# Attention and mixture-of-experts block on one core: score units in blocks of four, small tasks in the units' banks, and the four heads of a maxima stage on four row tiles

## The chip, the cores and the metric

The kernel runs on one core of one Trainium2 chip. A core has a matrix engine (TensorE, "PE" in the profile, with its weight loads listed apart as "PEld"), a vector engine (VectorE, "DVE"), an activation engine (ScalarE, "ACT"), a general engine (GpSimd, "POOL") and a queue that issues most DMAs (SyncE, "SP"). The metric is the device time of one launch in microseconds (us). SBUF is the on-chip memory, PSUM the eight result banks of TensorE, each 512 float32 columns wide on 128 partitions.

## The reference

```python
# x: (8, 256, 128) tokens, ctx: (8, 512, 128); 16 heads of width 8; 16 experts of width 256, top 4
x = x + tanh(g_xattn) * mha(Q=layernorm(x), K=ctx, V=ctx, mask)      # scores (256 x 512) per head and batch
    # scores = q k^T / sqrt(8), masked, softmax over the 512 keys, times v, then Wo
x = x + tanh(g_ffn) * experts(layernorm(x))
    # router softmax -> top 4 of 16, weights renormalised
    # out = sum over 16 experts of (gelu(h W1 + b1) W2 + b2) * weight
```

All in float32. The mask of this case keeps every key.

## The kernel before

The kernel has two parts. The attention goes through 8 batches; the mixture of experts follows and takes the last 210 us or so. The change touches the attention alone, and the few instructions at the seam.

The softmax needs the largest score of each query and head ahead of the exponentials. So the attention has two streams of scores.

- **Maxima scores** (`scores`, L1026): queries on the partitions, keys on the columns. For each batch, head group g (4 of them), half of the queries (2) and head i in the group (4), one matmul of 512 columns writes one of the three banks `sc`. Its stationary operand is `q_stack`, where the four heads of a group are stacked on the partitions, 32 rows each (8 selector rows and three runs of 8 rows that hold the high and low parts of q). Its moving operand is `k_pad`, where head i has numbers only in its own 32 rows, and zeros elsewhere. VectorE then takes a row maximum of the bank (`row_max`, L720): one instruction for each of 256 such matmuls.
- **Score units** (`scores_t`, L1041): keys on the partitions. A unit is one head and two key tiles, two matmuls of 256 columns into one of three banks `st`, and one exponential on ScalarE (`exp`, L546). There are 32 units in a batch, 256 in all. The minus maximum enters through `q_shift`, the stacked queries with the maxima added to their selector rows.

After every four units comes the work with the exponentials: `values` (L1057) multiplies them with v for one key tile. Its four matmuls write the partitions 0 to 31, 32 to 63 and so on of bank 6, on four column tiles of the array. Every eight units need four such stages, and they are spread: the stages of key tiles 0 and 1 stand behind units 6 and 7 of eight, those of tiles 2 and 3 behind units 2 and 3 of the next eight.

The maxima run 20 units ahead of the units (`LEAD = 20`). After 16 row maxima `minus_max` (L730) writes the negated maxima as a high and a low part with four VectorE instructions, `transpose_max` transposes them on TensorE, and `shift` (L745) adds them into `q_shift`, which the next 16 units read. The projections, the transposes, the output projection and the router logits of neighbouring batches are 13 small **tasks** in a batch, placed by hand at given units (`attention`, L1071). All tasks pass through bank 7 one after another: `passing` waits until the task before has been read out.

The order on every engine is written out by hand. TensorE's is the loop in `attention`, VectorE's and ScalarE's are the loops that call `row_max` and `exp`. An engine takes its instructions in that order, so whatever waits on it holds back all that stands behind it.

## Time and profile before

| what | us |
|---|---|
| median of 3 runs (lowest, highest) | 514.95 (514.76, 516.3) |
| the profiled execution, its own time | 515.58 |
| its span, first to last instruction | 513.5 |
| first unit of the attention starts at | 36.9 |
| last unit of the attention starts at | 297.9 |

| engine | busy us | share of the span |
|---|---|---|
| TensorE matmuls | 470.2 | 92% |
| VectorE | 406.2 | 79% |
| ScalarE | 323.8 | 63% |
| GpSimd | 169.5 | 33% |

Busy shares are averages over the whole span, over two parts with different limits. The start to start distance of the instructions on TensorE says more than their durations do, since its instructions overlap: a matmul of 512 columns is listed with some 0.40 us, and the next one starts 0.24 us after it.

### The profile page before, as it was taken

To read this page: it belongs to the slowest core of one execution; us is meant where nothing else is said; L and a number is where in the kernel's file an instruction comes from. 1 tells how busy PE (TensorE), PEld (TensorE's weight loads), DVE (VectorE), ACT (ScalarE), POOL (GpSimd) and SP (SyncE) were. 2 spreads that over 40 slices of the span, in tenths; PEclk is the share of its full clock that TensorE was granted. 3 is DMA by queue.
4 is the path that set the end of the run, shared out by engine and by line. 5 is a ranking of instruction groups with operands and counts; after the bars stand their busy time and mean duration, and the time that the engine had idled before them with its cause. 6 is when DMAs were issued, how large, how long until landed. Compare 5 with 4: busy or idle time off the path is not lost.

```text
span 513.5 us, 8273 instructions
## 1 busy us (share of the span) xinstructions
PE 470.2 (92%) x2908; PEld 320.0 (62%) x2908; DVE 406.2 (79%) x684; ACT 323.8 (63%) x481; POOL 169.5 (33%) x267
## 2 busy tenths in 40 slices
PE   4499899999999999999999895779999999999994
PEld 3156456566566656666656564548777777777783
DVE  6298788778787797777877535768999999999995
ACT  2407465666666666667666753628777777777772
POOL 6210440815626336254040327200422342222200
PEclk9759899999999999999999999889999999999999
DMA  7696062441433514323120050041233222234202
GB/s 246 199 250 158 12 194 63 114 124 57 118 104 104 140 57 117 100 90 108 42 63 1 1 146 23 1 157 42 99 142 119 104 103 102 102 134 151 106 1 85
DMA packets 34474, 52.38 MB, mean 102 GB/s; under 512 B 9104, under 2 KB 20768, under 8 KB 32704
## 3 DMA queue, kind: packets, MB, share of 16 engines
q1 hardware_dynamic: 33040, 51.04, 32.4%
q10 hardware_dynamic: 1392, 0.80, 0.6%
q8 instruction: 25, 0.41, 0.3%
q14 instruction: 17, 0.14, 0.1%
HBM read 41.20 MB, written 11.40 MB: 102 GB/s over the span
## 4 chain that ended last, share of the span: by engine, by line
PE 73%; DVE 14%; issue 7%; POOL 3%; ACT 2%; DMA 0%; ACTq 0%; DVEq 0%; POOLq 0%
PE banks L1166 14%; PE banks L1053 13%; PE banks L1067 11%; PE banks L1038 10%; PE banks L1153 5%; PE banks L1154 5%; PE banks L1155 5%; DVE maxes L726 4%; DVE k_pad L900 2%; DVE probs L896 2%; PE banks L978 2%; DVE neg_m L741 1%; PE banks L971 1%; PE banks L963 1%; PE banks L1012 1%
## 5 line engine op out<-in xcount | busy, mean ns | idle before, releaser
L726 DVE TENSOR_REDUCE maxes<-banks 128x1 f32<-128x512 f32 x256 | 166.6, 685 | 41.6 <-PE banks L1038 40.8
L553 ACT ACTIVATE probs<-banks 128x512 f32<-128x512 f32 x256 | 143.4, 598 | 85.3 <-PE banks L1053 84.9
L1053 PE MATMUL banks<-q_shift,k_pad 128*128 128x256 f32 x512 | 120.2, 319 | 0.2 <-DVE q_shift L750 0.2
L1053 PEld LDWEIGHTS banks<-q_shift,k_pad 128*128 128x128 f32 x512 | 84.5, 191 | 42.3 <-ACT probs L553 23.9
L1038 PE MATMUL banks<-k_pad,q_stack 128*128 128x512 f32 x256 | 106.3, 428 | 4.0 <-DVE maxes L726 2.1
L1166 PE MATMUL banks<-k_pad,w_hi 128*128 128x512 f32 x256 | 93.3, 406 | 9.4 <-DVE k_pad L900 8.7
L896 DVE TENSOR_TENSOR probs<-probs,v_one 128x1024 f32<-128x1024 f32 x64 | 81.3, 1272 | 15.8 <-ACT probs L633 7.7
L900 DVE TENSOR_TENSOR k_pad<-probs,k_pad 128x1024 fp32r<-128x1024 f32 x63 | 89.3, 1418 | 0.6 <-ACT k_pad L639 0.4
L633 ACT ACTIVATE probs<-banks,b 128x1024 f32<-128x1024 f32 x64 | 71.6, 1119 | 27.8 <-PE banks L1155 27.7
L639 ACT ACTIVATE k_pad<-probs 128x1024 fp32r<-128x1024 f32 x64 | 67.9, 1062 | 24.6 <-PE banks L1166 20.8
L1067 PE MATMUL banks<-probs,v_one 128*32 128x256 f32 x1024 | 82.1, 393 | 0.0
L1166 PEld LDWEIGHTS banks<-k_pad,w_hi 128*128 128x128 f32 x256 | 48.5, 189 | 25.9 <-DVE k_pad L900 13.9
L1038 PEld LDWEIGHTS banks<-k_pad,q_stack 128*128 128x128 f32 x256 | 50.7, 199 | 9.5 <-issue 5.0
L447 POOL TENSOR_SCALAR w_hi<-w_raw 128x512 fp32r<-128x512 f32 x16 | 17.7, 1109 | 108.4 <-DMA w_raw<-in_experts 77.9
L1153 PE MATMUL banks<-h_lo,w_hi 128*128 128x512 f32 x128 | 52.0, 406 | 0.0
L1154 PE MATMUL banks<-h_hi,w_lo 128*128 128x512 f32 x128 | 51.7, 404 | 0.0
L1155 PE MATMUL banks<-h_hi,w_hi 128*128 128x512 f32 x128 | 51.4, 402 | 0.0
L1166 PE MATMUL banks<-k_pad,w_lo 128*128 128x512 f32 x128 | 51.0, 399 | 0.0
L1067 PEld LDWEIGHTS banks<-probs,v_one 128*32 128x32 f32 x1024 | 20.3, 108 | 31.2 <-issue 29.7
L449 POOL TENSOR_TENSOR w_lo<-w_raw,w_hi 128x512 fp32r<-128x512 f32 x16 | 30.8, 1926 | 1.3
L374 POOL TENSOR_SCALAR maskq<-maskq_u 128x1024 bf16<-128x1024 uint8 x8 | 8.4, 1044 | 65.0 <-issue 42.3
L1153 PEld LDWEIGHTS banks<-h_lo,w_hi 128*128 128x128 f32 x128 | 24.8, 194 | 7.0 <-issue 1.2
(126 smaller groups left out, 438.9 us busy)
## 6 DMA issues: line engine op xcount, KB each, us to landing
v_one<-expert_weights SPq DMA_DIRECT2D x12, 1024.0 KB, 4.6
k_pad<-k_rows SPq DMA_DIRECT2D x128, 64.0 KB, 1.9
k_rows<-k_hi SPq DMA_DIRECT2D x16, 256.0 KB, 3.1
q_stack<-q_rows SPq DMA_DIRECT2D x32, 128.0 KB, 2.8
w_raw<-in_experts SPq DMA_DIRECT2D x16, 256.0 KB, 4.9
v_one<-expert_weights SPq DMA_DIRECT2D x8, 512.0 KB, 5.2
ctx_t<-in_ctx_t SPq DMA_DIRECT2D x8, 256.0 KB, 2.7
k_rows<-k_lo SPq DMA_DIRECT2D x8, 256.0 KB, 3.0
```

Source lines behind the costliest of these rows:

```text
L553: act.activation(probs[:, kt:kt + 2, i, :], st[u % 3].rearrange("p (k q) -> p k q", k=2), ACT.Exp, scale=SCALE).then_inc(exp_done, 1)
L633: act.activation(gel[k % 2], hid[k % 2].rearrange("p a c -> p (a c)"), ACT.Gelu, bias=b1[:, e, k % 2:k % 2 + 1]).then_inc(gelu_ok, 1)
L726: dve.tensor_reduce(maxes[:, b % 2, qt, g, i:i + 1], sc[n % 3], AX_X, ALU.max).then_inc(max_done, 1)
L896: dve.tensor_tensor(gw[k % 2], gel[k % 2], weights, ALU.mult).then_inc(gw_ok, 1)
L900: dve.tensor_tensor(g_lo[:, v % 2, :], gw[v % 2], g_hi[:, v % 2, :].bitcast(F32), ALU.subtract).then_inc(g_lo_ok, 1)
L1038: pe.matmul(sc[n % 3], q_stack[:, b % 2, g, qt * P:(qt + 1) * P], k_pad[s][:, i, :], start=not masked, stop=True).then_inc(sc_full, 1)
L1053: last = pe.matmul(st[u % 3][:, s * NQ:(s + 1) * NQ], k_pad[u // 8 % KBUFS][:, i, (kt + s) * P:(kt + s + 1) * P], q_shift[:, u // 16 % 2, ...
L1067: last = pe.matmul(ov[R * i:R * (i + 1), :], v_one[:, b % 2, kt, HG * i + g, :], probs[:, kt, i, :], start=kt == 0, stop=kt == KT - 1)
L1153: pe.matmul(hid[k % 2][:, c, :], w_hi[:, n, w], h_lo[:, h], start=True, stop=False)
L1154: pe.matmul(hid[k % 2][:, c, :], w_lo[:, n, w], h_hi[:, h], start=False, stop=False)
L1155: last = pe.matmul(hid[k % 2][:, c, :], w_hi[:, n, w], h_hi[:, h], start=False, stop=True)
L1166: last = pe.matmul(out, wt[:, n, w], gt[:, k % 2, g], start=False, stop=True, skip_group_check=True)
```

## The change

What it does:

- **Blocks.** Four units form a block, 64 in all, 8 in a batch. TensorE issues in every block: four units, then two `values` stages, then up to two tasks, then the maxima scores of a block five ahead (`LEAD = 5`).
- **Quads on row tiles.** The maxima scores of the four heads of a block are one group: four matmuls of 512 columns into the four banks 0 to 3, each with only its own 32 partitions of `q_stack` and `k_pad` as operands, so on one of four row tiles of the array. One semaphore increment stands behind the last. The next group waits until the maxima of the one before have been taken.
- **One maximum for four heads.** `row_max` reads the four banks with one VectorE instruction (64 instead of 256 instructions).
- **Tasks in the units' banks.** Bank 7 now holds what the values stages write. The tasks take turns with the units in banks 4, 5 and 6: unit or task n takes bank n mod 3 of one common list and waits until number n - 3 of it has been read out.
- **Minus maximum.** The second selector row is -1 instead of 1, and `minus_max` is two instructions instead of four.
- **Task places.** They are assigned by block (`passing`). On GpSimd the halves of k and q come earlier in a batch, on SP the stores of q too. The router logits of batch 6 move behind the attention.

```diff
+BLOCKS = UNITS // HG
-LEAD = 20
+LEAD = 5
...
-        sc = [banks[:, n, :] for n in (0, 1, 2)]
-        st = [banks[:, n, :] for n in (3, 4, 5)]
-        ov = banks[:, 6, 0:NQ]
+        sc = banks[:, 0:4, :]
+        st = [banks[:, n, :] for n in (4, 5, 6)]
+        ov = banks[:, 7, 0:NQ]
...
+        def passing(b, kk):
+            for_act = {0: ("xn_t", b + 2), 1: ("k", b + 2), 2: ("q", b + 2), 3: ("attn_t", b - 1), 4: ("x1_t", b - 2),
+                       7: ("v", b + 1)}
+            for_dve = {1: ("heads_t0", b - 1), 2: ("heads_t1", b - 1), 3: ("max_t", 2 * b + 1), 4: ("wo", b - 1),
+                       6: ("logits", b - 2), 7: ("max_t", 2 * b + 2)}
...
-            def row_max(n):
+            def row_max(s):
-                dve.wait_ge(sc_full, n + 1)
-                dve.tensor_reduce(maxes[:, b % 2, qt, g, i:i + 1], sc[n % 3], AX_X, ALU.max).then_inc(max_done, 1)
+                dve.wait_ge(sc_full, s + 1)
+                dve.tensor_reduce(maxes[:, b % 2, qt, g, :], sc, AX_X, ALU.max).then_inc(max_done, 1)
...
+            def next_bank(task, b):
+                n = place[task, b]
+                if n >= 3:
+                    pe.wait_ge(*taken(*ORDER[n - 3]))
+                return st[n % 3]
...
-                wait(pe, max_done, n - 2)
-                pe.matmul(sc[n % 3], q_stack[:, b % 2, g, qt * P:(qt + 1) * P], k_pad[s][:, i, :],
-                          start=not masked, stop=True).then_inc(sc_full, 1)
+                wait(pe, max_done, s)
+                for i in range(HG):
+                    tile = slice(R * i, R * (i + 1))
+                    last = pe.matmul(sc[:, i, :], q_stack[tile, b % 2, g, qt * P:(qt + 1) * P], k_pad[s // 2 % KBUFS][tile, i, :],
+                                     start=not masked, stop=True)
+                last.then_inc(sc_full, 1)
...
+                for k in range(B * BLOCKS):
+                    for j in range(HG):
+                        scores_t(HG * k + j, masked)
+                    if k % 2:
+                        values(k // 2, 0)
+                        values(k // 2, 1)
+                    elif k:
+                        values(k // 2 - 1, 2)
+                        values(k // 2 - 1, 3)
+                    for task in passing(k // BLOCKS, k % BLOCKS):
...
+                    if k + LEAD < B * BLOCKS:
+                        scores(k + LEAD, masked)
```

On TensorE, in the middle of a batch, this stood before, with the maxima scores at L1038, the units at L1053 and the values stages at L1067:

```order
L1053 MATMUL banks<-q_shift,k_pad 128x256 [waits exp_done]
L1053 MATMUL banks<-q_shift,k_pad 128x256
L1038 MATMUL banks<-k_pad,q_stack 128x512 [waits max_done]
L1067 MATMUL banks<-probs,v_one 32x256 [waits exp_done]
L1067 MATMUL banks<-probs,v_one 32x256 x3
L1053 MATMUL banks<-q_shift,k_pad 128x256 [waits exp_done]
L1053 MATMUL banks<-q_shift,k_pad 128x256
L1038 MATMUL banks<-k_pad,q_stack 128x512 [waits max_done,ld_k2]
L1053 MATMUL banks<-q_shift,k_pad 128x256 [waits exp_done]
L1053 MATMUL banks<-q_shift,k_pad 128x256
L1038 MATMUL banks<-k_pad,q_stack 128x512 [waits max_done]
```

A maxima score stood behind every unit, and a wait for an exponential ahead of every unit. On TensorE now, in block 5 of a batch, which has no task, with the maxima scores at L1037:

```order
L1037 MATMUL banks<-k_pad,q_stack 128x512 [waits max_done,ld_k4]
L1037 MATMUL banks<-k_pad,q_stack 128x512 x3
L1053 MATMUL banks<-q_shift,k_pad 128x256 [waits exp_done]
L1053 MATMUL banks<-q_shift,k_pad 128x256
L1053 MATMUL banks<-q_shift,k_pad 128x256 [waits exp_done]
L1053 MATMUL banks<-q_shift,k_pad 128x256
L1053 MATMUL banks<-q_shift,k_pad 128x256 [waits exp_done]
L1053 MATMUL banks<-q_shift,k_pad 128x256
L1053 MATMUL banks<-q_shift,k_pad 128x256 [waits exp_done]
L1053 MATMUL banks<-q_shift,k_pad 128x256
L1067 MATMUL banks<-probs,v_one 32x256 [waits exp_done]
L1067 MATMUL banks<-probs,v_one 32x256 x3
```

The four units stand one behind another, and the fourth waits for the exponential of the first. On VectorE, around one pair of negated maxima, this stood before:

```order
L726 TENSOR_REDUCE maxes<-banks 128x1 [waits sc_full] x2
L737 TENSOR_SCALAR neg_m<-maxes 128x2x4 [waits mt_full,max_done]
L737 TENSOR_SCALAR neg_m<-maxes 128x2x4
L741 SCALAR_TENSOR_TENSOR neg_m<-maxes,neg_m 128x2x4 [waits negm_hi]
L741 SCALAR_TENSOR_TENSOR neg_m<-maxes,neg_m 128x2x4
L726 TENSOR_REDUCE maxes<-banks 128x1 [waits sc_full,xbo_ok]
L726 TENSOR_REDUCE maxes<-banks 128x1 [waits sc_full] x2
L750 TENSOR_TENSOR q_shift<-banks,q_stack 128x512 [waits st_full,mt_full]
```

and this stands there now:

```order
L726 TENSOR_REDUCE maxes<-banks 128x4 [waits sc_full]
L736 TENSOR_SCALAR neg_m<-maxes 128x2x2x4 [waits mt_full,max_done]
L738 TENSOR_TENSOR neg_m<-maxes,neg_m 128x2x2x4 [waits negm_hi]
L745 TENSOR_TENSOR q_shift<-banks,q_stack 128x512 [waits st_full,mt_full]
L726 TENSOR_REDUCE maxes<-banks 128x4 [waits sc_full,xbo_ok]
L763 SCALAR_TENSOR_TENSOR x<-banks,tgates,x_bo 128x256 [waits x1t_full,ln2_done,xbo_ok,wo_full]
L697 BN_STATS stats<-x 128x6 [waits x1_ok]
L697 BN_STATS stats<-x 128x6
L726 TENSOR_REDUCE maxes<-banks 128x4 [waits sc_full]
```

The addition into `q_shift` follows the negated maxima directly, with no maxima between them, and the residual (L763) and its statistics stand between two whole maxima.

## Rows read from the trace of the kernel before

**Rows 1.** The page: the chain that ended last, by engine.
```profile
PE 73%; DVE 14%; issue 7%; POOL 3%; ACT 2%; DMA 0%; ACTq 0%; DVEq 0%; POOLq 0%
```
**Rows 2.** Busy by stretch: us, PE, PEld, DVE, ACT, POOL busy (instructions), PEclk, DMA share, GB/s.
```profile
26.00:40.00 14.00, 13.35 (x34) 7.69 (x34) 13.70 (x27) 2.00 (x4) 2.09 (x2) 0.55 0.97 247
150.00:180.00 30.00, 29.20 (x234) 18.21 (x234) 23.07 (x47) 19.47 (x40) 15.63 (x31) 1.00 0.39 106
315.00:320.00 5.00, 1.62 (x7) 1.25 (x6) 0.75 (x1) 0.10 (x1) 3.19 (x7) 0.86 0.00 0
```
**Rows 3.** Timeline of PE, batch 3: start us, us, line, operation, count [idle before <-releaser].
```profile
155.34 1.02 PE L967 MATMUL banks<-ctx_t,wqkvo 128*128 128x512 f32 x2
...
160.03 0.40 PE L1053 MATMUL banks<-q_shift,k_pad 128*128 128x256 f32 x2
160.27 0.40 PE L1038 MATMUL banks<-k_pad,q_stack 128*128 128x512 f32 x1
...
160.96 0.39 PE L1038 MATMUL banks<-k_pad,q_stack 128*128 128x512 f32 x1
161.28 0.64 PE L1067 MATMUL banks<-probs,v_one 128*32 128x256 f32 x8
161.85 0.51 PE L1053 MATMUL banks<-q_shift,k_pad 128*128 128x256 f32 x2
162.19 0.40 PE L1038 MATMUL banks<-k_pad,q_stack 128*128 128x512 f32 x1
162.52 0.64 PE L1067 MATMUL banks<-probs,v_one 128*32 128x256 f32 x8
...
168.16 0.41 PE L1012 MATMUL banks<-ident,neg_m 128*128 128x128 f32 x2 [0.51 <-DVE neg_m L741]
168.33 0.48 PE L1053 MATMUL banks<-q_shift,k_pad 128*128 128x256 f32 x2
...
184.87 0.41 PE L1012 MATMUL banks<-ident,neg_m 128*128 128x128 f32 x2 [0.30 <-DVE neg_m L741]
...
188.99 1.02 PE L967 MATMUL banks<-ctx_t,wqkvo 128*128 128x512 f32 x2
```
**Rows 4.** Timeline of PE: the router logits, four loads with 16 columns behind each.
```profile
175.09 0.62 PE L1005 MATMUL banks<-rw,xn_t 128*128 128x16 f32 x4
175.56 0.48 PE L1053 MATMUL banks<-q_shift,k_pad 128*128 128x256 f32 x2
```
**Rows 5.** Timeline of PE at the end of the attention.
```profile
287.83 0.98 PE L1053 MATMUL banks<-q_shift,k_pad 128*128 128x256 f32 x6
...
290.31 0.97 PE L1053 MATMUL banks<-q_shift,k_pad 128*128 128x256 f32 x6
...
292.92 0.41 PE L997 MATMUL banks<-ident,xn 128*128 128x128 f32 x2 [1.07 <-POOL xn L433]
...
300.44 1.07 PE L1067 MATMUL banks<-probs,v_one 128*32 128x256 f32 x16
```
**Rows 6.** Timeline of ACT: the exponential of the unit at 161.85.
```profile
162.39 0.60 ACT L553 ACTIVATE probs<-banks 128x512 f32<-128x512 f32 x1 [0.30 <-PE banks L1053]
```
**Rows 7.** Timeline of DVE: first maxima, statistics of x in batch 0, a residual.
```profile
24.80 9.66 DVE L726 TENSOR_REDUCE maxes<-banks 128x1 f32<-128x512 f32 x16 [1.83 <-PE banks L1038]
...
36.15 0.68 DVE L750 TENSOR_TENSOR q_shift<-banks,q_stack 128x512 fp32r<-128x512 f32 x1
...
51.52 2.41 DVE L671 BATCH_NORM_STATS2 stats<-x_sb 128x6 f32<-128x128 f32 x12
...
57.05 3.07 DVE L726 TENSOR_REDUCE maxes<-banks 128x1 f32<-128x512 f32 x5
...
188.24 0.48 DVE L768 SCALAR_TENSOR_TENSOR x<-banks,tgates,x_bo 128x256 f32<-128x256 f32 x1 [0.52 <-PE banks L990]
```
**Rows 8.** Timeline of PE: the first unit, and the wait behind those statistics.
```profile
36.89 0.80 PE L1053 MATMUL banks<-q_shift,k_pad 128*128 128x256 f32 x2 [0.18 <-DVE q_shift L750]
...
57.88 0.47 PE L1038 MATMUL banks<-k_pad,q_stack 128*128 128x512 f32 x1 [2.08 <-DVE maxes L726]
```

More of the change, by code:

```diff
@@ new lines, in build @@
+        ORDER = [("max_t", 0)]
+        for k in range(B * BLOCKS):
+            ORDER += [("unit", HG * k + j) for j in range(HG)] + [p for p in passing(k // BLOCKS, k % BLOCKS) if p]
+        place = {item: n for n, item in enumerate(ORDER)}
+        def bank_of(task, b):
+            early = {("k", 0): 3, ("k", 1): 4, ("v", 0): 5, ("q", 0): 6, ("q", 1): 6, ("xn_t", 0): 7, ("xn_t", 1): 7}
+            late = {("logits", B - 2): 5, ("heads_t0", B - 1): 6, ("heads_t1", B - 1): 7, ("attn_t", B - 1): 6,
+                    ("wo", B - 1): 7, ("x1_t", B - 1): 6, ("logits", B - 1): 7}
+            if (task, b) in place:
+                return st[place[task, b] % 3]
+            return banks[:, early.get((task, b), late.get((task, b))), :]
@@ new lines, in _ @@
+            minus_max(0)
+            shift(0)
+            for k in range(B * BLOCKS):
+                b, kk = k // BLOCKS, k % BLOCKS
+                n = k + LEAD - 1
+                if n < B * BLOCKS:
+                    row_max(n)
+                    if n % 4 == 3:
+                        minus_max(n // 4)
+                task, at = passing(b, kk)[1] or ("", 0)
+                if task.startswith("heads_t"):
+                    normalise(at, int(task[-1]))
+                if task == "max_t":
+                    shift(at)
+                if task == "wo":
+                    residual(at)
+                    x1_statistics(at, 0)
+                    if b == B - 1:
+                        for step in range(1, 4):
+                            x1_statistics(at, step)
+                if task == "logits":
+                    logits_out(at)
+                if 0 < b < B - 1 and kk == 5:
+                    x1_statistics(b - 1, 1)
+                    x1_statistics(b - 1, 2)
+                if 0 < b < B - 1 and kk == 6:
+                    x1_statistics(b - 1, 3)
+                if b == 0 and kk == 1:
+                    dve.wait_ge(ld_x, 16)
+                    x_statistics(slice(2 * QT, TT), 4 * QT + 11)
+                if b == B - 1 and kk == 4:
+                    router(0)
@@ L891, in weigh @@
+            weights_out(0, [banks[:, 2, :], banks[:, 3, :]])
             def weigh(v, k, weights):
@@ L905, in first_weigh @@
                 weigh(v, k, cw_first[e])
+            logits_out(B - 2)
             normalise(B - 1, 0)
```

256 lines of the change are left out of this document (82 added, 174 removed).

## The prediction

> **What bounds the kernel now.** I read the chain that ended last first. It has 73% of the span on TensorE and 14% on VectorE [rows 1]. The busy times by stretch agree: between 150 and 180 us TensorE is busy for 29.20 of 30 us, VectorE for 23.07, ScalarE for 19.47, at a granted clock of 1.00 [rows 2]. So in the attention every tenth of a microsecond taken from TensorE's row counts, and one added costs as much, until VectorE's 23 of 30 are passed. The timeline then gives the pitch, start to start. One batch repeats after 188.99 - 155.34 = 33.65 us. In plain flow a unit takes 160.27 - 160.03 = 0.24, and a maxima score has as many columns, so 0.24 too. A values stage, a unit behind it and a score come to 162.52 - 161.28 = 1.24. In it the stage is 0.57 (161.28 to 161.85), the unit 0.34 and the score 0.33 [rows 3]. So going into and out of the column tiles costs 0.09 ahead (the array empties) and 0.10 behind (the weight load is not covered), 0.19 together. Four units, four scores and two stages are 4 x 0.48 + 2 x (1.24 - 0.48) = 3.44. A batch has eight times that, 27.5; the 6.1 left are its tasks and two waits.
>
> **The new block on TensorE, without a task.** It starts on weights that nothing covers, so the units start at 0, 0.34 and 0.58. The fourth needs the bank of the first. The exponential of a unit starts 162.39 - 161.85 = 0.54 after it and takes 0.60 [rows 3, 6], and the hand-over to TensorE takes 36.89 - 36.83 = 0.06 [rows 7, 8]. The fourth unit starts at 1.21 in place of 0.82. This stall of 0.4 is new: before, the third unit after another started 1.4 later (3 x 0.48), more than the 1.21. Its load is uncovered too, and the array empties behind it: 0.24 + 0.10 + 0.09 brings the first values stage to 1.64. Two stages in one go cost 0.57 + (1.07 - 0.64) = 1.00 [rows 3, 5]: to 2.64.
>
> **The quad is what the trace does not show.** If the four heads run at the same time, it costs one score's columns, 0.24, the first load 0.10, the emptying 0.09 and 0.02 for issue: 0.45. For it speaks the values stage: eight matmuls of 256 columns that would take 8 x 0.12 = 0.96 in single file at the units' rate take 0.57 [rows 3]; that is on column tiles. Below, with the load hidden: 0.33. If the weight loads go one behind another: four loads with only 16 columns behind each took 175.56 - 175.09 = 0.47, so 0.12 each [rows 4], and the quad costs 0.45 + 3 x 0.12 = 0.80. If the matmuls go in single file: 4 x 0.24 + 0.19 = 1.15, and with each load uncovered 4 x 0.34 + 0.09 = 1.45. I take 0.45, since the values stage is the nearest row with tiles at work together. The ends 0.33 and 1.45 go into the range.
>
> The Trainium skill, page "TensorE: Matmul & The Clock Gate", section "Measured speedup vs the span model", gives 3.07 times for four row tiles of K=32, N=512. By it the columns would cost 4 x 0.24 / 3.07 = 0.31 in place of 0.24 and the sum would be 4 us longer, an estimate. No run before shows it. The same page, "LDWEIGHTS (loading the stationary operand)", has the rule that a load's time follows its columns and not its rows, a load of 32 x 128 as long as one of 128 x 128. This speaks against the change: the four loads of a quad would stay as long as they were. Whether they overlap is rival B below.
>
> With 0.45 the block ends at 3.09, against 3.44: -0.35 in each of 59 blocks with a quad, **-20.6**.
>
> **What stands against it,** by the same rows:
> - Tasks keep their length, but now stand between the values stages and the quad, so the array has to empty once more, 0.10 in some 50 blocks: **+5.0**.
> - The waits of TensorE for the negated maxima, 0.51 and 0.30 in a batch [rows 3], go, since the four small VectorE instructions become two and no longer stand in a row of score units: seven batches, **-5.7**.
> - But the shift now comes last before the units that need it. From the issue of the maxima's transposes, 0.41 until they are out, 0.68 for the addition, 0.07 for the hand-over is 1.16; TensorE has 0.17 + 0.09 + 0.45 = 0.71 of work in between [rows 3, 7]. 15 waits of 0.45: **+6.8**.
> - One maximum over four banks: 16 small ones take 9.66, 0.604 each [rows 7], so four take 2.42, less three fixed parts. I take 2.25. It fits in the block of 3.1 and in what goes on between two quads (the bank group is single now). In block 4 of a batch the residual (0.48, [rows 7]) and two statistics instructions, which I count as that again, stand ahead of the next maximum, and the following quad waits some 0.3: six batches, **+1.8**.
> - Batch 0: the statistics of x hold VectorE for 57.05 - 51.52 = 5.5 [rows 7]. Before, TensorE waited 2.08 for it [rows 8]. Now 5.5 + 2 x 2.25 = 10.0 stand against two blocks, 6.2: a wait of 3.8, **+1.7**.
> - Start: the four first quads take turns with their maxima. 24.80 + 4 x 2.25 + 3 x 1.0 (a quad at the clock of 0.55 that this stretch has [rows 2], and its hand-overs) is 36.8, and 1.8 for negation, transposes and shift give 38.6 against 36.89 for the first unit [rows 8]: **+1.7**. TensorE idles most of that time, so I let the higher clock come later, with twice the time for some 3 us: **+1.5**.
> - The last five blocks have no quad: 2.64 against 290.31 - 287.83 = 2.48 [rows 5]: **+0.8**. The wait of 1.07 for the normalised x1 there [rows 5] goes, as that task has been moved on by a block and a half: **-1.0**.
>
> ScalarE has 4 x 0.60 and some 0.6 of copies in a block, below 3.1, so it adds only the stall counted. SP and GpSimd move work earlier in the batch, the halves and the stores of k and q; the keys that they feed are wanted a batch later, so nothing, and it would cost at most the landing of a load. The sum is -7.7. The profiled execution took 515.58, so 507.9 by it, and **507.3** against the median 514.95, 0.63 lower.
>
> **Rivals.**
> - A, the forecast: 0.52. Its own range is 501 to 514.
> - B, the four weight loads of a quad pass one at a time: the quad is 0.80, and 59 x 0.35 = +20.6 gives 528, slower. For it: the 0.12 per load of [rows 4], full-width loads like these; against: the eight narrow loads of a values stage finish inside its 0.57 with the columns. It decides from a quad of 0.45 + 7.7 / 59 = 0.58 on, as from there the gain is gone. The rule on loads named above would lead here if nothing overlapped. 0.22.
> - C, the change doesn't do what it says: the row tiles don't run together. 1.15 to 1.45 a quad, +41 to +59: 548 to 566. Nothing in the trace excludes it, as no two row tiles stand there. 0.10.
> - D, TensorE's stalls bring the lower clock back inside the attention, as around 315 to 320, where it was busy for 1.62 of 5 us and the clock mean was 0.86 [rows 2]. Twice the TensorE time (some 2.2) for a fifth of the blocks is +28: 535. Against: the new block keeps TensorE at work for over 80%. 0.05.
> - E, better than my sum: the load is hidden (0.33 a quad, -7), or the shift waits (6.8) overlap with the fourth unit's stall: 500 or somewhat less. 0.11.
>
> **The numbers.** A measurement of this kernel can tell about 0.3%, 1.5 us, from no change. Faster by more needs below 513.4: 0.83 of A and all of E, 0.54. Within: 0.09 of A and a little of B, 0.07. Slower: the rest of A, nearly all of B, C and D, 0.39. The range 499 to 531 leaves out C, most of D and the lower part of E. A's own is 501 to 514.
>
> **What would show it.** In the timeline of the changed kernel, in a block without a task: the distance from the start of the quad to the next unit (0.45, or 0.80 for B, 1.15 or more for C); four units with a gap of about 0.6 ahead of the fourth, with the exponential as the releaser; 1.00 for the two stages. The blocks should repeat at 3.1, the batches at 31.7 to 32. VectorE's maximum should take about 2.3. Waits of some 0.45 for `q_shift` should stand ahead of units 0 and 16 of a batch. The first unit should start at 38.6. The part of the experts, from the last unit on, should keep its length. A quad above 0.58, or TensorE waiting for `maxes` in every block, would make the prediction wrong.

## The result: 3 us faster, where 7.6 were forecast

| kernel | median us | lowest to highest | ratio to before, 95% interval |
|---|---|---|---|
| before | 514.86 (20 runs) | 512.93 to 517.24 | |
| after | 511.88 (20 runs) | 510.21 to 515.65 | 0.9946 (0.9928 to 0.9963) |
| after, run again beside the last experiments | 512.13 (10 runs) | 508.88 to 516.07 | 0.9945 (0.9914 to 0.9976) |

The sign was right and the size was not: 507.3 was forecast. The profiled execution of after took 515.56 us, 3.7 above its median, with a span of 513.5, as long as before's. The profile of the second row of after has a span of 510.1, 2.0 under its median. Below, the two are set side by side where the difference matters.

The page of after: the chain that ended last, by engine and by line, and groups of the maxima and of the quads' weight loads (line, engine, operation, tiles, count | busy us, mean ns | idle before them, what ended it).

```profile
PE 44%; DVE 37%; ACT 7%; issue 7%; POOL 2%; DVEq 1%; DMA 0%; ACTq 0%; POOLq 0%
DVE k_pad L893 14%; PE banks L1053 11%; PE banks L1067 11%; DVE probs L889 9%; ACT probs L563 6%; DVE maxes L726 6%; PE banks L1037 4%; PE banks L1144 4%; DVE q_shift L745 2%; PE banks L975 2%; PE banks L968 1%; PE banks L1133 1%; PE banks L1131 1%; PE banks L1132 1%; PE banks L960 1%
...
L726 DVE TENSOR_REDUCE maxes<-banks 128x4 f32<-128x2048 f32 x64 | 146.3, 2285 | 23.9 <-PE banks L1037 23.8
L1037 PEld LDWEIGHTS banks<-k_pad,q_stack 32*128 32x128 f32 x256 | 13.2, 192 | 28.2 <-issue 18.3
```

TensorE's matmuls are busy for 446.7 us, 23.5 less than before. Its share of the chain has gone from 73% [rows 1] to 44%, but most of that says nothing about the change: 23% of the span now goes to two VectorE lines of the experts (L893 and L889; the same two had 2% each before), and the change doesn't touch the experts. In that part the chain runs along TensorE in before's profile and along VectorE in both of after's, at nearly the same length (206.1 and 206.5 us). In the attention alone, from 70 to 265 us, the units, the values stages and the maxima scores of TensorE have 50% of the chain, where they had 72%; the exponentials have 12%, the maxima 8% and the shift 5%. So TensorE no longer sets the pace alone: it now waits, in small pieces, for work that comes back from the other two.

The middle of the attention in after, TensorE's timeline (start us, us, line, operation, tiles, count, and in brackets the idle time before it and what ended it):

```profile
161.55 0.97 PE L1053 MATMUL banks<-q_shift,k_pad 128*128 128x256 f32 x6
162.74 0.50 PE L1053 MATMUL banks<-q_shift,k_pad 128*128 128x256 f32 x2 [0.21 <-ACT probs L563]
163.18 1.07 PE L1067 MATMUL banks<-probs,v_one 128*32 128x256 f32 x16
164.18 0.62 PE L1002 MATMUL banks<-rw,xn_t 128*128 128x16 f32 x4
164.72 0.51 PE L1037 MATMUL banks<-k_pad,q_stack 32*128 32x512 f32 x4
165.16 0.98 PE L1053 MATMUL banks<-q_shift,k_pad 128*128 128x256 f32 x6
...
168.79 0.38 PE L1009 MATMUL banks<-ident,neg_m 128*128 128x128 f32 x2
169.10 0.51 PE L1037 MATMUL banks<-k_pad,q_stack 32*128 32x512 f32 x4
169.95 0.97 PE L1053 MATMUL banks<-q_shift,k_pad 128*128 128x256 f32 x6 [0.35 <-DVE q_shift L745]
...
172.58 0.44 PE L955 MATMUL banks<-ident,xn 128*128 128x128 f32 x2
172.95 0.51 PE L1037 MATMUL banks<-k_pad,q_stack 32*128 32x512 f32 x4
...
176.01 1.12 PE L964 MATMUL banks<-ctx_t,wqkvo 128*128 128x512 f32 x2
...
184.70 0.44 PE L981 MATMUL banks<-ident,attn 128*128 128x128 f32 x2
185.25 0.41 PE L1009 MATMUL banks<-ident,neg_m 128*128 128x128 f32 x2
...
192.16 1.07 PE L1067 MATMUL banks<-probs,v_one 128*32 128x256 f32 x16
193.55 0.51 PE L1037 MATMUL banks<-k_pad,q_stack 32*128 32x512 f32 x4 [0.32 <-DVE maxes L726]
...
208.45 1.12 PE L964 MATMUL banks<-ctx_t,wqkvo 128*128 128x512 f32 x2
```

and VectorE's second instruction for the negated maxima in the same stretch:

```profile
184.78 0.32 DVE L738 TENSOR_TENSOR neg_m<-maxes,neg_m 128x16 f32<-128x16 f32 x1
```

What is to be seen, always start to start:

- The quad takes 165.16 - 164.72 = 0.44. The four heads do run together.
- The fourth unit starts 1.19 after the first, held for 0.21 by ScalarE. The pair of values stages takes 1.00. A block without a task is 1.19 + 0.44 + 1.00 + 0.44 = 3.07, against 3.44 worked out for before.
- Ahead of the units behind a new shift stand 0.85 in place of 0.44: a wait of 0.41, twice in a batch. Ahead of the quad at 193.55 stand 1.39 in place of 1.00: a wait of 0.39 for the maxima, once in a batch.
- A batch repeats after 208.45 - 176.01 = 32.44, where it was 33.65 before [rows 3]. By the forecast's terms it would be 31.94: 33.65 - 0.35 x 8 - 0.81 + 0.10 x 7 + 0.90 + 0.30.
- The tasks have grown. The two transposes of the negated maxima took 168.33 - 168.16 = 0.17 until the next instruction before [rows 3] and take 169.10 - 168.79 = 0.31 now.
- In block 3 of a batch a wait for the negated maxima is left, though the profile marks none there. From the attention's transposes (L981) to those of the negated maxima (L1009) 185.25 - 184.70 = 0.55 go by. VectorE ends the negated maxima at 185.10, and the weight load of L1009 starts at 185.21. Where they have long been ready, in a kernel shown further down, the same two steps are 0.27 apart. So about 0.28 is the wait.

The prediction gives its sum as -7.7. Its terms, as it prints them, add up to -8.0 (-27.3 and +19.3), so by them the time would be 507.0 and not 507.3; the table goes by the terms.

Where the time went, stretch by stretch. The marks are the first unit of batches 1 and 7, and VectorE's last residual, on which the rest of the program hangs (for before, then after; in after's second profile they stand at 72.42, 264.18 and 303.64):

```profile
71.25 0.50 PE L1053 MATMUL banks<-q_shift,k_pad 128*128 128x256 f32 x2
...
269.87 0.51 PE L1053 MATMUL banks<-q_shift,k_pad 128*128 128x256 f32 x2
...
307.37 0.48 DVE L768 SCALAR_TENSOR_TENSOR x<-banks,tgates,x_bo 128x256 f32<-128x256 f32 x1 [1.52 <-PE banks L990]
```

```profile
73.66 0.98 PE L1053 MATMUL banks<-q_shift,k_pad 128*128 128x256 f32 x6 [0.35 <-DVE q_shift L745]
...
265.47 0.98 PE L1053 MATMUL banks<-q_shift,k_pad 128*128 128x256 f32 x6 [0.35 <-DVE q_shift L745]
...
305.03 0.48 DVE L763 SCALAR_TENSOR_TENSOR x<-banks,tgates,x_bo 128x256 f32<-128x256 f32 x1 [0.82 <-PE banks L987]
```

| change of length, us | by the forecast's terms | after | after, run again |
|---|---|---|---|
| up to the first unit of batch 1 | +2.9 | +2.4 | +1.2 |
| batches 1 to 6 | -10.3 | -6.8 | -6.9 |
| from there to the last residual | -0.6 | +2.1 | +2.0 |
| from there to the end | 0 | +2.3 | +0.3 |
| sum | -8.0 | 0.0 | -3.4 |

The last row but one explains the two profiles: between 310 and 345 us the granted clock was 0.85 before, 0.76 in the profile of after and 0.85 in that of its second run. That is the execution, not the change. Two errors are left, and both hold in both profiles: 3.4 to 3.5 us in the steady batches and 2.6 to 2.7 in the last one. Some 0.5 to 1.7 came back at the start.

The last batch, in after (TensorE, then VectorE, then a window with us, PE, PEld, DVE, ACT and POOL busy, the granted clock, the DMA share, GB/s):

```profile
289.25 0.72 PE L1053 MATMUL banks<-q_shift,k_pad 128*128 128x256 f32 x4
292.02 0.74 PE L1053 MATMUL banks<-q_shift,k_pad 128*128 128x256 f32 x4 [2.05 <-DVE logits L769]
...
291.79 0.18 DVE L769 TENSOR_TENSOR logits<-banks,rows 128x32 f32<-128x32 f32 x1
...
294.00:296.00 2.00, 2.00 (x14) 1.54 (x11) 0.02 (x1) 0.66 (x2) 0.40 (x1) 0.50 0.00 0
```

The router logits of batch 5 lie in one of the three banks of the units. VectorE reads them out only behind its whole first router chain (L791 to L814, 285.44 to 291.8), and the third unit after them needs the bank. TensorE stands still for 2.05. Behind the stall the granted clock is lower for some microseconds: 0.84 from 292 to 294, 0.50 from 294 to 296 and 0.81 from 296 to 298. Before, the tasks had a bank of their own and no unit waited for a read-out.

### The profile page after: what moved, and what is told of

It is laid out like the page before. It is cut to its first block, busy times and chain, and to the rows that moved or that the text cites. A ratio compares the mean times of both kernels' runs of the same rounds, so it can differ in the third digit from the quotient of the medians.

```text
span 513.5 us, 8046 instructions
## 1 busy us (share of the span) xinstructions
PE 446.7 (87%) x2908; PEld 303.1 (59%) x2908; DVE 381.7 (74%) x460; ACT 317.5 (62%) x481; POOL 169.0 (33%) x267
## 4 chain that ended last, share of the span: by engine, by line
PE 44%; DVE 37%; ACT 7%; issue 7%; POOL 2%; DVEq 1%; DMA 0%; ACTq 0%; POOLq 0%
DVE k_pad L893 14%; PE banks L1053 11%; PE banks L1067 11%; DVE probs L889 9%; ACT probs L563 6%; DVE maxes L726 6%; PE banks L1037 4%; PE banks L1144 4%; DVE q_shift L745 2%; PE banks L975 2%; PE banks L968 1%; PE banks L1133 1%; PE banks L1131 1%; PE banks L1132 1%; PE banks L960 1%
## 5 line engine op out<-in xcount | busy, mean ns | idle before, releaser
L563 ACT ACTIVATE probs<-banks 128x512 f32<-128x512 f32 x256 | 132.6, 602 | 71.9 <-PE banks L1053 71.5
L726 DVE TENSOR_REDUCE maxes<-banks 128x4 f32<-128x2048 f32 x64 | 146.3, 2285 | 23.9 <-PE banks L1037 23.8
L1053 PE MATMUL banks<-q_shift,k_pad 128*128 128x256 f32 x512 | 98.2, 315 | 19.3 <-ACT probs L563 11.6
L1144 PE MATMUL banks<-k_pad,w_hi 128*128 128x512 f32 x256 | 94.7, 412 | 9.0 <-DVE k_pad L893 9.0
L1053 PEld LDWEIGHTS banks<-q_shift,k_pad 128*128 128x128 f32 x512 | 71.2, 194 | 49.9 <-ACT probs L563 23.7
L889 DVE TENSOR_TENSOR probs<-probs,v_one 128x1024 f32<-128x1024 f32 x64 | 81.1, 1269 | 18.2 <-ACT probs L633 8.4
L893 DVE TENSOR_TENSOR k_pad<-probs,k_pad 128x1024 fp32r<-128x1024 f32 x63 | 89.3, 1418 | 0.8 <-ACT k_pad L639 0.7
L1067 PE MATMUL banks<-probs,v_one 128*32 128x256 f32 x1024 | 71.2, 397 | 0.0
L1037 PE MATMUL banks<-k_pad,q_stack 32*128 32x512 f32 x256 | 34.5, 526 | 12.3 <-DVE maxes L726 10.4
L1067 PEld LDWEIGHTS banks<-probs,v_one 128*32 128x32 f32 x1024 | 27.2, 111 | 20.8 <-issue 1.3
L1037 PEld LDWEIGHTS banks<-k_pad,q_stack 32*128 32x128 f32 x256 | 13.2, 192 | 28.2 <-issue 18.3
L1132 PEld LDWEIGHTS banks<-h_hi,w_lo 128*128 128x128 f32 x128 | 24.8, 194 | 6.0
```

Source lines behind the costliest of these rows:

```text
L563: act.activation(probs[:, kt:kt + 2, i, :], bank_of("unit", u).rearrange("p (k q) -> p k q", k=2), ACT.Exp, scale=SCALE).then_inc(exp_done, 1)
L726: dve.tensor_reduce(maxes[:, b % 2, qt, g, :], sc, AX_X, ALU.max).then_inc(max_done, 1)
L889: dve.tensor_tensor(gw[k % 2], gel[k % 2], weights, ALU.mult).then_inc(gw_ok, 1)
L893: dve.tensor_tensor(g_lo[:, v % 2, :], gw[v % 2], g_hi[:, v % 2, :].bitcast(F32), ALU.subtract).then_inc(g_lo_ok, 1)
L1037: last = pe.matmul(sc[:, i, :], q_stack[tile, b % 2, g, qt * P:(qt + 1) * P], k_pad[s // 2 % KBUFS][tile, i, :], start=not masked, stop=True)
L1053: last = pe.matmul(bank[:, s * NQ:(s + 1) * NQ], k_pad[u // 8 % KBUFS][:, i, (kt + s) * P:(kt + s + 1) * P], q_shift[:, u // 16 % 2, g % 2 ...
```

## The experiments

### Row tiles undone

All 128 partitions as operands again; head i has zeros outside its 32 rows, so the numbers are the same.

```diff
-    pe.matmul(sc[:, i, :], q_stack[tile, ...], k_pad[...][tile, i, :], ...)
+    pe.matmul(sc[:, i, :], q_stack[:, ...], k_pad[...][:, i, :], ...)
```

> The changed kernel with the row tiles undone: each of the four maxima matmuls of a block uses all 128 partitions of q_stack and k_pad again, everything else stays. Theory 1 (TensorE's row is still what bounds a block, and every change of the array's tiling costs an emptying and an uncovered load, 0.2 us): a block without a task goes from 3.07 us to about 3.60 (4 x 0.24 = 0.96 for the quad in place of 0.44, no uncovered load in the unit behind it), a block with a task gains only about 0.4 since the emptying between task and quad goes too. Over 59 quads +22 to +30 us: 534 to 542 us. Theory 2 (VectorE's maxima of 2.29 us and the single group of four banks bound the block, TensorE is hidden behind it): less than +8 us.

Measured: 534.96 us (534.69 to 535.3), ratio 1.0394 (1.0358 to 1.0431), in the range of theory 1.

```profile
173.20 1.17 PE L1037 MATMUL banks<-k_pad,q_stack 128*128 128x512 f32 x4
174.20 0.87 PE L1053 MATMUL banks<-q_shift,k_pad 128*128 128x256 f32 x6
```

The quad is 1.00 in place of 0.44, so rivals B and C are out. The row tiles are worth 23 us, less than 59 x 0.56 = 33, since the longer quad gives something back: it covers the shift (TensorE waits 0.8 us for it in all, 5.3 in after), and a task ahead of it is not a change of shape (how much that is was not measured by itself). Everything else in the change together costs some 20 us.

### The quad inside the units

The quad stands between the third and the fourth unit of its block instead of at the block's end, to fill the 0.21 that the fourth waits. Its maxima stand ahead of the block's task on VectorE.

```diff
     for j in range(HG):
+        if j == 3 and k + LEAD < B * BLOCKS:
+            scores(k + LEAD, masked)
         scores_t(HG * k + j, masked)
 ...
-    if k + LEAD < B * BLOCKS:
-        scores(k + LEAD, masked)
```

> The changed kernel with the quad of maxima scores moved from the end of a block to between its third and its fourth unit (and each maximum one place earlier on VectorE, ahead of the block's own task). Theory 1: the fourth unit waits 0.4 us for the exponential of the first anyway, and the quad (0.44) fits into that wait; the quad between tasks and units also cost two tiling changes, of which one goes in blocks with a task. A block without a task 3.07 -> 2.7, one with a task 0.5 less; the shift wait ahead of units 0 and 16 grows from 0.4 to 0.6. Sum -25 us: 485 to 490 us. Theory 2 (VectorE and the four banks bound the block): the quads then wait for the maxima, gain under 8 us, 504 us or more. Blocks without a task may be held at 2.29 + 0.5 + 0.07 = 2.86 in either.

Measured: 516.26 us (514.52 to 518.96), ratio 1.0027 (1.0006 to 1.0049). A miss, 26 us above the range of theory 1 and in that of theory 2 (504 us or more). TensorE's waits in groups (line <- releaser: us in total, times, longest):

```profile
PE banks L1054 <- DVE q_shift L745: 14.1, 15, 1.5
PE banks L1038 <- DVE maxes L726: 10.0, 7, 2.5
...
PE banks L1054 <- DVE logits L769: 4.0, 6, 2.1
```

The wait for the exponentials went (0.4 us in all, 11.6 in after). The waits for the shift grew from 5.3 us in after to 14.1, and units wait for the read-outs of tasks (logits 4.0, q 3.3), of which after has only the 2.05 of the last batch. VectorE's maximum of 2.29 starts late in the block and stands ahead of the task's read-out and of the shift. The forecast had counted the distance that the quad no longer takes and not what the quad had been covering.

### The maxima transposes as the first of two tasks

In blocks 3 and 7 of a batch the transposes of the negated maxima go ahead of the other task.

```diff
-    for task in passing(k // BLOCKS, k % BLOCKS):
+    for task in in_order(k // BLOCKS, k % BLOCKS):   # max_t first
```

> The changed kernel with the transposes of the maxima ahead of the other task of blocks 3 and 7 (ahead of the values projection and of the transposes of the attention). Theory 1: the wait of 0.35 to 0.45 for q_shift ahead of units 0 and 16 of a batch goes behind the v projection (block 7) and shrinks by 0.3 in block 3, against a new wait of some 0.15 for the negated maxima: -3 us, 508 to 510 us. Rival: the negated maxima aren't ready, TensorE waits there instead and nothing is won (within 1 us of 511.9).

Measured: 511.18 us (510.42 to 511.78), ratio 0.9929 (0.9902 to 0.9956); after stands at 0.9946, inside that interval. It is the rival that holds.

```profile
165.08 0.41 PE L1014 MATMUL banks<-ident,neg_m 128*128 128x128 f32 x2 [0.31 <-DVE neg_m L743]
```

The wait for the shift is all but gone (0.9 us in all, 5.3 in after), and one of 0.31 for the negated maxima stands in its place. The two are ends of one chain on VectorE (maximum, negation, transposes, shift). Moving TensorE's part of it within the block doesn't shorten it.

### The clock at the start

Extra matmuls of 512 columns, whose results nothing reads, behind the first four quads (five each, four behind the last), to keep TensorE at work while the first maxima run.

```diff
     for n in range(LEAD - 1):
         scores(n, masked)
+        for _ in range(5 if n < LEAD - 2 else 4):
+            pe.matmul(st[1], q_stack[:, 0, 0, 0:P], k_pad[0][:, 0, :], start=True, stop=True)
```

> The changed kernel with four or five extra matmuls of 512 columns, whose result is overwritten, after each of the first four quads, while TensorE would wait for the maxima. If the low rate of TensorE's matmuls up to 47.8 us in the changed kernel (38.5 us before) comes from its idle time in the start, they run at the full rate from about the first unit on, and the kernel gains 2 to 3 us: 509 to 510. Rival: the rate rises by itself at a time that the extra matmuls don't move, or the time was hidden behind the statistics of x that VectorE does then: within 1 us of 511.9.

Measured: 512.4 us (509.71 to 514.64), ratio 0.9951 (0.993 to 0.9972): nothing won, as the rival has it. From its profile, the first units, and a window (us, then PE, PEld, DVE, ACT and POOL busy, the granted clock, the DMA share, GB/s):

```profile
36.91 2.34 PE L1053 MATMUL banks<-q_shift,k_pad 128*128 128x256 f32 x8 [0.34 <-DVE q_shift L745]
...
38.00:45.00 7.00, 7.00 (x39) 3.99 (x38) 5.99 (x19) 4.04 (x9) 1.05 (x1) 0.61 0.95 221
```

The quads from the second on ran at the higher rate (0.43 or 0.44 start to start in place of 0.73), and the first unit came at 36.9 in place of 38.8. But TensorE was busy for only 1.97 of the 4 us from 34 to 38, then the granted clock had a mean of 0.61 between 38 and 45 us, half its full level for most of that time, and the first units are listed with 2.34 for eight matmuls, as long as after's. The 2 us are still there at the first unit of batch 1: 70.46 in this profile, 72.42 in after's second. The execution profiled was the fastest of the twelve. What the others lost, its trace can't say, so this stays open: the first unit can be brought forward, and the median did not follow.

### The last batch's read-out

VectorE reads the router logits of batch 5 out inside the first router chain, behind its top-8 step.

```diff
-    if task == "logits":
+    if task == "logits" and b < B - 1:
         logits_out(at)
 ...
     if b == B - 1 and kk == 4:
-        router(0)
+        router(0, midway=lambda: logits_out(B - 3))
```

> The changed kernel with one step of VectorE moved: in the last batch the sum that reads out the router logits of batch 5 stands inside the first router chain, behind its top-8 step, where it stood behind the whole chain. Theory (in the last batch TensorE's units wait for a bank that this read-out frees, 2.05 us at 292.02, and the clock falls after it): that wait goes, the experts start about 2 us earlier, 509.0 to 510.5 us. Rival (the wait only hides the next one, for the maxima of the last quads or for the second router): 511 to 512.5 us.

Measured: 509.42 us (508.37 to 511.33), ratio 0.9883 (0.9847 to 0.9919). TensorE, then VectorE:

```profile
288.37 0.50 PE L1053 MATMUL banks<-q_shift,k_pad 128*128 128x256 f32 x2 [0.17 <-ACT probs L563]
...
291.29 1.03 PE L1019 MATMUL banks<-ident,rt 128*16 128x128 f32 x8 [0.83 <-DVE rt L814]
...
287.46 0.19 DVE L769 TENSOR_TENSOR logits<-banks,rows 128x32 f32<-128x32 f32 x1 [1.47 <-PE banks L1002]
```

The wait of 2.05 is gone; 0.83 of it comes back ahead of the weights' transposes, which need the end of the router chain. The lower clock behind the stall is gone too: it is 1.00 in every window from 285 to 296 us. The stretch from the first unit of batch 7 to the last residual (263.44 to 300.51) is 37.1 us, 2.5 shorter than in after and 0.4 shorter than before, where the forecast's terms have 0.6. The median is 2.5 us below after's, in the range expected. So the last batch's miss is that one read-out and the slower matmuls behind its stall.

### The quad ahead of the tasks

Order in a block: units, values, quad, tasks. Only the maxima transposes stay ahead of the quad. The conditions for the last blocks are left out here.

```diff
+    if not found or found[0][0] != "max_t":
+        scores(k + LEAD, masked)
     for name, at in found:            # max_t first
         tasks[name](at, next_bank(name, at))
+        if name == "max_t":
+            scores(k + LEAD, masked)
```

> The changed kernel with the quad of maxima scores directly behind the two values stages and the passing task behind the quad; only the transposes of the negated maxima (every fourth block) stay ahead of it. A block then goes from column tiles to row tiles to full tiles, and the task shares the full stretch of the units. Theory (a task between values and quad costs 0.22 us more than its matmuls, for a load that nothing covers and an emptying at either side; and the shift wait of 0.35 to 0.41 us gets a task as cover): 5 blocks of a batch lose 0.22, and about 15 shift waits fall from 0.4 to 0.1 or less: 8.8 + 4.5 = 13 us less, 497 to 503 us. Rival (the tasks' cost is their own matmuls and the chain through the exponentials sets the block): 508 to 512 us. If only the shift waits go: 506 to 508 us.

Measured: 520.68 us (518.45 to 524.33), ratio 1.0121 (1.0065 to 1.0177). A miss in the time, but the trace answers the question. TensorE, then VectorE:

```profile
174.54 0.44 PE L956 MATMUL banks<-ident,xn 128*128 128x128 f32 x2
174.74 1.71 PE L1054 MATMUL banks<-q_shift,k_pad 128*128 128x256 f32 x8
...
177.38 0.50 PE L1038 MATMUL banks<-k_pad,q_stack 32*128 32x512 f32 x4
...
182.25 0.51 PE L1038 MATMUL banks<-k_pad,q_stack 32*128 32x512 f32 x4 [0.45 <-DVE maxes L727]
...
179.41 0.26 DVE L753 RECIPROCAL inv<-banks 128x16 f32<-128x16 f32 x1 [2.46 <-PE banks L976]
...
179.91 2.28 DVE L727 TENSOR_REDUCE maxes<-banks 128x4 f32<-128x2048 f32 x1
```

The transposes of xn take 0.20 until the next instruction where they took 172.95 - 172.58 = 0.37 in after, those of the heads 0.35 (178.78 to 179.13), where they took 0.53 in after (176.97 to 177.50). So a task between column tiles and row tiles does cost 0.17 more than one with full tiles behind it. But the quad at 177.38 is done before 178, and its maxima start at 179.91: VectorE's order has the heads' read-out ahead of them, and that now waits for transposes that stand behind the quad. The next quad waits for the maxima. TensorE waits 17.1 us for maxima in this kernel and 11.3 for negated maxima, where it waited 10.4 and 3.1 in after (2.8 of each of the two sums for the negated maxima is one wait at the start). The expectation had looked at TensorE's order alone. With VectorE's order changed as well this was not tried.

### The tasks ahead of the values stages

```diff
     for j in range(HG):
         scores_t(HG * k + j, masked)
+    for task in passing(k // BLOCKS, k % BLOCKS):
+        ...
     if k % 2:
         values(k // 2, 0)
```

> The changed kernel with the passing tasks between the four units and the two values stages. It takes away the same two changes of tile shape as the kernel with the quad first, but each task now asks for a bank of the ring while ScalarE is still behind. Theory (switches cost 0.22 us in a task block, but a bank of the ring that is asked for directly behind the units costs about 0.21 to 0.25 more for each of some 60 tasks): 8.8 to 13 us less and 12 to 15 more, 509 to 516 us; the transposes of the maxima are then hidden behind values and quad, which takes off up to 5: so 506 to 514 us. Rival (the bank wait is only moved, since the fourth unit waits for the same exponentials anyway): 495 to 503 us.

Measured: 521.29 us (517.45 to 521.81), ratio 1.0112 (1.009 to 1.0135), over the range expected.

```profile
187.56 0.41 PE L1009 MATMUL banks<-ident,neg_m 128*128 128x128 f32 x2 [1.00 <-DVE neg_m L738]
```

A unit whose load nothing covers takes 0.34 to the next instruction [rows 3]. Here 0.49 go by from the fourth unit to the task (181.42 to 181.91). That leaves 0.15 for its bank (the profile names no releaser), less than the 0.21 to 0.25 expected. What the expectation lacked is the wait of 1.00 for the negated maxima, 12.3 us in all against 3.1 in after: VectorE writes them at the end of the same block, and the transposes had been brought forward by the 1.0 of the values stages.

### Both latencies covered: four kernels of one family

The kernels above say that the quad wants to be early in the block (then its maxima end in time for the read-outs) and the transposes of the maxima want work between them and the next units. In this one both are done: the quad stands behind the first unit of its block instead of at the end, the maxima transposes ahead of the fourth unit. Only the added places are shown; the old ones go.

```diff
     for j in range(HG):
+        if j == 1 and k + LEAD < B * BLOCKS:
+            scores(k + LEAD, masked)
+        if j == 3:
+            for task in passing(k // BLOCKS, k % BLOCKS):
+                if task and task[0] == "max_t":
+                    transpose_max(task[1], next_bank(*task))
         scores_t(HG * k + j, masked)
 ...
     # VectorE, ahead of the loop, and in it
+    row_max(LEAD - 1)
-    n = k + LEAD - 1
+    n = k + LEAD
```

> The changed kernel with each quad of maxima scores one block ahead of its place behind the first of the four units, its maxima ahead of the block's task on VectorE, and the transposes of the negated maxima between the third and the fourth unit, so that the shift of the queries has the values stages as cover. Theory (the quad between third and fourth unit gained nothing because the maxima and the shift were then late, about 0.9 us twice a batch, and the quads waited for maxima): with both given time, a block without a task is 2.9 us and a batch 29 to 30.5 where it was 32.4: 488 to 498 us. Rival (the ring of three banks and the read-outs of the tasks bound the block, whatever stands where): batch 32 or more, 508 to 516 us.

With the maxima transposes back behind the values stages:

> The kernel with the early quad and the early maxima transposes, one half undone: the quad stays behind the first of the four units and its maxima ahead of the task on VectorE, but the transposes of the negated maxima go back behind the values stages. Theory (each half hides a latency of its own; behind the values stages nothing covers the shift, which then costs 0.7 us twice a batch): 492.8 + 15 x 0.7 = 503 us, 500 to 506, with waits of about 0.7 for q_shift. Rival (the early quad alone brings the gain): 492 to 495 us.

With the quad back between the third and the fourth unit:

> The same kernel, the other half undone: the transposes of the maxima stay ahead of the fourth unit, the quad goes back between the third and the fourth unit. Theory (a quad that stands 0.9 us later leaves its maxima 0.9 us too little before the block's task and the next quad): waits for maxima, for read-outs by VectorE and for the shift of 0.3 to 0.9 us in about half of the blocks, 502 to 512 us. Rival (the early transposes alone bring the gain): 492 to 496 us.

| median us | maxima transposes behind the values | ahead of the fourth unit |
|---|---|---|
| quad behind the fourth unit, values and task (after) | 511.9 | |
| quad between third and fourth unit | 516.3 | 511.6 (510.63 to 512.2) |
| quad behind the first unit | 499.6 (498.54 to 502.97) | 492.8 (491.7 to 493.97) |

The early quad is worth 16.7 to 18.8 us, the early transposes 4.7 to 6.8; the single steps against before are 0.9712 (0.966 to 0.9764), 0.9935 (0.9915 to 0.9955) and for both 0.9558 (0.9529 to 0.9587). A row of the kernel with the late quad and early transposes, then rows of the early quad with late transposes:

```profile
185.89 0.95 PE L1058 MATMUL banks<-q_shift,k_pad 128*128 128x256 f32 x6 [1.19 <-DVE q_shift L749]
```

```profile
177.88 0.44 PE L982 MATMUL banks<-ident,attn 128*128 128x128 f32 x2
178.15 0.38 PE L1010 MATMUL banks<-ident,neg_m 128*128 128x128 f32 x2
179.31 0.50 PE L1054 MATMUL banks<-q_shift,k_pad 128*128 128x256 f32 x2 [0.78 <-DVE q_shift L745]
```

The first answers its expectation, and its time (511.6) is in the range: with the late quad the shift stands behind a maximum that isn't done, and early transposes don't help. The second came out 3.4 us below the 503 expected, 0.4 below the range. Its first two rows also give the 0.27 used above. The waits were a little longer than the 0.7 forecast (0.78 here, 12.4 us in all). The sum had left out that the early transposes take a bank of the ring and put a wait of some 0.23 for the exponentials ahead of the fourth unit, which goes with them: 3.2 us in all with both halves, 0.4 here. That is 2.8 of the 3.4.

The kernel with both, TensorE in a batch, and VectorE's shift:

```profile
136.62 1.12 PE L969 MATMUL banks<-ctx_t,wqkvo 128*128 128x512 f32 x2
...
165.79 1.13 PE L969 MATMUL banks<-ctx_t,wqkvo 128*128 128x512 f32 x2
...
192.03 0.44 PE L960 MATMUL banks<-ident,xn 128*128 128x128 f32 x2
192.22 0.48 PE L1058 MATMUL banks<-q_shift,k_pad 128*128 128x256 f32 x2
...
174.00 0.68 DVE L749 TENSOR_TENSOR q_shift<-banks,q_stack 128x512 fp32r<-128x512 f32 x1
```

Both the time (492.8) and the batch, 165.79 - 136.62 = 29.17 where it was 32.4 in after, are in the range expected. A block without a task takes 3.13 from values stage to values stage (180.18 to 183.31), not 2.9: its quad waits 0.28 for the maxima behind the residual. The quad fills the place in which the fourth unit waited, and the task of xn costs 192.22 - 192.03 = 0.19. The shift runs beside the values stages, and the units behind it no longer wait.

### The two gains together

The kernel with early quad and early transposes, and the read-out of the last batch inside the router chain.

> The kernel with the early quad and the early transposes, and with the read-out of batch 5's router logits inside the first router chain. Theory (the two gains lie in different stretches and add): 492.8 less 2.5 = 490.3, 489.5 to 491.5 us. Rival (the maxima of the last quads or the second router take the wait's place): 492 to 493.5 us.

Measured: 489.26 us (488.27 to 492.54), ratio 0.9497 (0.9466 to 0.9527). This is 0.2 below the range expected. It is the fastest of all: 26 us less than before in the same runs, and 22.9 less than after.

## Why the prediction missed the size

By its own steps:

- **The sum.** Its own terms give -8.0, not -7.7. This slip is no part of the miss; it made the forecast look 0.3 us closer.
- **What bounds the kernel, and the block.** Right. 3.09 was worked out and 3.07 measured; the quad 0.45 and 0.44; the fourth unit at 1.21 and at 1.19; the values stages 1.00 and 1.00.
- **The unknown, a quad on row tiles.** The choice of the values stage as the nearest row held. The run without row tiles shows what it was worth: 1.00 in place of 0.44. The 0.02 for issue was read from no row; it is too small to be seen here.
- **"Tasks keep their length, but ... the array has to empty once more, 0.10 in some 50 blocks."** This is the first term that failed. Of a period of 32.44, eight blocks are 24.56, the shift waits 0.82 and the wait for maxima 0.39, which leaves 6.67 for the tasks. Before, 33.65 - 27.5 - 0.81 left 5.34. That is 1.33 more, where the term has 0.70. About 0.28 of it is the wait of the next point; the other 1.05 is 0.15 in each of the seven task blocks and not 0.10. The prediction had itself worked out that going into a tile shape and out of it costs 0.09 and 0.10, and charged only one of the two where the task is a shape of its own between column tiles and row tiles: its first load is not covered, and the array empties behind it. The quad ahead of the tasks shows it directly (0.37 to 0.20, 0.53 to 0.35), 0.17 to 0.18 for a task.
- **"The waits of TensorE for the negated maxima ... go."** One of the two went, the one in block 7, where the values projection stands ahead of the transposes. In block 3 only the attention's transposes do, and a wait of about 0.28 is left. VectorE ends the negated maxima 0.40 after TensorE has started those transposes (185.10 against 184.70), and the prediction had not set these two times against each other.
- **The steady batches together.** The two steps are short by 0.63 in a batch, and the block, the shift waits and the wait behind the residual give 0.15 of it back, so 0.5. Six times that is 3.0 of the 3.5 us that are missing; where the other 0.5 went stays open.
- **The last batch.** The prediction said nothing of the units' wait for the logits' bank. It had looked for what waits in front of the task (GpSimd's x1), not for who needs the bank behind it. It costs 2.05 in the trace, with the lower clock behind it 2.5 in the run that removes it. That clock is rival D on a small scale: a stall of TensorE, and then matmuls at half rate.
- **Shift waits.** 0.45 forecast, 0.41 measured (in batch 7, where no quad stands ahead of unit 16, the profile has a wait of 0.78). **Wait behind the residual:** 0.3 forecast, 0.39 measured, ahead of the quad named. **Maximum:** 2.25 to 2.3 forecast, 2.29 measured. **First unit:** 38.6 forecast, 38.8 measured.
- **Batch 0.** TensorE waits 1.14 us for the maxima behind the statistics of x in after, and 2.23 in its second profile, where 3.8 was forecast: the units before them ran at half rate, up to 47.8 and 45.7 us, so VectorE had more time, and two terms that were added overlap. The half rate lasted longer than the 3 us forecast, and it came back from 54.1 to 61.3 us in the one profile and from 52.1 to 56.2 in the other. The whole stretch was forecast at +2.9 and came at +2.4 and +1.2.
- **Experts' part.** From the last residual on it is 206.5 in the repeated profile and was 206.1 before: unchanged, as said. In the first profile it is 2.3 longer, at the lower clock.

The Trainium skill, page "TensorEngine Tiling (Array Packing)", section "Key Properties", states that a change of tiling mode drains TensorE, and that different tiles can load and multiply in parallel. The traces here agree with both: 0.17 for a full-size task put between two tiled stages, and four weight loads of 192 ns that keep PEld busy for only 13.2 / 64 = 0.21 us a quad. So they overlap, against rival B. The rule that a load of 32 x 128 is as long as one of 128 x 128, from the Trainium skill, page "TensorE: Matmul & The Clock Gate", section "LDWEIGHTS (loading the stationary operand)", holds here too (192 ns against 194), but it decides nothing where four run at once.

The factor of 3.07 for four row tiles (the Trainium skill, page "TensorE: Matmul & The Clock Gate", section "Measured speedup vs the span model") would have made the quad 0.52, an estimate. The trace has 0.44, both changes of shape included.

## What to carry to other kernels

Count a change of tile shape at both ends of each group of instructions: here 0.09 to empty and 0.10 for an uncovered load, and a small full-size task between two tiled stages paid 0.17 to 0.18, nearly the whole pair. Once the bounding engine has been relieved, list for each step what it had been covering: the same quad gained nothing, or 17 us more, depending on its place in the block and so on whether its maximum (2.29 us) ended before the read-outs and the shift that stand behind it on VectorE. And when transient results share a ring of banks, look at each one's read-out in its engine's order, also in the last batch, where that order is another.

## What was not expected of the hardware

- The first quads and units of after ran at half rate (a quad 0.73 start to start, 41.15 to 41.88, where it is 0.44 later), up to 47.8 us in one profile and about 45.7 in the other. The first profile lists a granted clock of 1.00 between 38 and 45 us all the same; the second, of the same kernel with the same distances, lists 0.50:

```profile
38.00:45.00 7.00, 6.93 (x37) 4.70 (x40) 6.00 (x8) 4.15 (x8) 1.04 (x1) 0.50 0.90 210
```

So the 1.00 is not to be trusted there. The distance from start to start shows the rate; the listed clock of a short window alone does not.
- More work for TensorE at the start brought the higher rate to the quads, from 26 us on. It was lost again for some 7 us from the first unit on, and the median did not change.
- A stall of 2.05 us of TensorE in the last batch was followed by matmuls at half rate (granted clock 0.50 from 294 to 296 us). With the stall gone the clock stayed at 1.00 and the stretch was 2.5 us shorter, more than the stall.
